# Flamingo-gated attention with a mixture of experts: the bank, order and lag of the expert stage's chunks

### Which function is being tuned?

```python
def ffn(x, gate_w, gate_b, We1, be1, We2, be2, We3, be3, ws1, bs1, ws2, bs2, ws3, bs3):
    xf = x.reshape(-1, 128)                      # 2048 tokens
    orig = softmax(xf @ gate_w.T)                # 16 experts
    scores = orig + gate_b
    # the 2 best of 4 groups (by the sum of a group's 2 best), in them the 2 best experts
    combine = (one_hot(idx, 16) * weights[..., None]).sum(1)
    h = silu(xf @ We1 + be1) * (xf @ We3 + be3)  # INTER = 64 per expert
    y = einsum("te,ted->td", combine, h @ We2 + be2)
    z = (silu(xf @ ws1 + bs1) * (xf @ ws3 + bs3)) @ ws2 + bs2
    return y + z

x = x + tanh(g_xattn[0]) * attention(layernorm(x), ctx, ctx)
x = x + tanh(g_ffn[0]) * ffn(layernorm(x), ...)
```

### Which lines change?

The diff changes only the order, the banks and the lags of the expert stage. The third gate chunk (`EXTRA`) goes to the two banks of `bank_st`. The transposed weights (`ps_ct`) get a bank of `bank_st`, and the last logits go to `bank_ot` and are made in four pieces at steps 8, 9, 12, 13. Two products of VectorE move ahead of the last pieces of the first routing. The second routing starts two steps later and takes six steps. The down products start later and trail the gate chunks by five (before, by two), and the transposes of weights and outputs move with them.

```diff
--- before.py
+++ after.py
@@ -75,14 +75,16 @@
 STAT_GROUPS = ((0, 1), (1, 2), (2, 3), (3, 4), (4, 5), (5, 6), (6, 8))
 WARM_UP = 20
 SLOTS = 2
+EXTRA = 2
 U_BUFS = 13
 H_BUFS = 4
 CB_BUFS = 6
-LAG = 2
+LAG = 5
 DRAIN = 4
-WEIGHTS_AT = (3, 4, 16, 17)
-OUT_AT = (14, 20, 29)
-DOWNS = (0,) * 4 + (1,) * 5 + (2, 4, 6, 8, 10, 12)
+WEIGHTS_AT = (5, 6, 20, 21)
+OUT_AT = (15, 23, 32)
+DOWNS = (0,) * 4 + (1,) * 6 + (2, 4, 6, 8)
+LOGITS_AT = (8, 9, 12, 13)
 NB1 = 2 * CH + 1
 
 
@@ -131,6 +133,11 @@
     c[:, C_LOWER:C_END] = (np.tril(np.ones((GROUPS, GROUPS)), -1)
                            - (KEEP_GROUPS - 0.5) * np.eye(GROUPS)).reshape(-1)
     return c
+
+
+def sums_of(c):
+
+    return SLOTS if c == EXTRA else c % SLOTS
 
 
 def expert_of(c):
@@ -248,11 +255,12 @@
         ps_xt = bank_t2[:, 0, SEQ:2 * SEQ]
         ps_xt_last = bank_st[:, 1, :]
         ps_logit = bank_t2[:, 0, SEQ:SEQ + TPB * E].rearrange("p (n e) -> p n e", e=E)
-        ps_logit_last = bank_st[:, 1, 0:PT * E].rearrange("p (n e) -> p n e", e=E)
+        ps_logit_last = bank_ot[:, 0, 0:PT * E].rearrange("p (n e) -> p n e", e=E)
         ps_w = bank_ot[:, 0, 0:E + NB1]
-        ps_h = [[bank_s[:, 0, :], bank_s[:, 1, :]], [bank_t[:, 0, :], bank_t2[:, 0, :]]]
+        ps_h = [[bank_s[:, 0, :], bank_s[:, 1, :]], [bank_t[:, 0, :], bank_t2[:, 0, :]],
+                [bank_st[:, 0, :], bank_st[:, 1, :]]]
         ps_y = [bank_av[:, 0, :], bank_st[:, 0, :]]
-        ps_yt, ps_ct = bank_ot[:, 0, :], bank_ot[0:C_SETS * E, 0, :]
+        ps_yt, ps_ct = bank_ot[:, 0, :], bank_st[0:C_SETS * E, 1, :]
 
 
         x0_in, xr_in, c0_in, cr_in, cst_in, gl_in = (
@@ -690,7 +698,7 @@
                 if part == 0:
                     dve.wait_ge(logit_out, EARLY_LOGITS)
                 else:
-                    dve.wait_ge(logit_done, EARLY_LOGITS + 1)
+                    dve.wait_ge(logit_done, EARLY_LOGITS + len(LOGITS_AT))
                 v.tensor_reduce(shift[:, n], here, AX_X, ALU.max, negate=True).then_inc(soft_step, 1)
                 dve.wait_ge(soft_step, past + 1)
                 v.tensor_tensor(shifted[:, n, :], here, shift[:, n].unsqueeze(2).to_broadcast([P, PT, E]),
@@ -931,6 +939,7 @@
 
             def gated(c):
                 k, slot = expert_of(c), c % SLOTS
+                sums = ps_h[sums_of(c)][1]
                 old = c - U_BUFS
                 if old >= 0:
                     if expert_of(old) == RCH:
@@ -939,7 +948,7 @@
                         dve.wait_ge(hid_done, routed_before(old) + 1)
                 dve.wait_ge(h3_done, c + 1)
                 dve.wait_ge(silu_done, c + 1)
-                v.scalar_tensor_tensor(u[:, c % U_BUFS, :], ps_h[slot][1], bcol[:, CH + k:CH + k + 1],
+                v.scalar_tensor_tensor(u[:, c % U_BUFS, :], sums, bcol[:, CH + k:CH + k + 1],
                                        s1[:, slot, :], ALU.add, ALU.mult).then_inc(u_done, 1)
 
             def finish(g):
@@ -956,33 +965,34 @@
             unit_pair_out(B - 1, 1)
             choose(0, 4)
             choose(0, 5)
+            gated(0)
+            gated(1)
             choose(0, 6)
-            gated(0)
+            gated(2)
             choose(0, 7)
-            gated(1)
+            gated(3)
             unit_pair_out(B - 1, 3)
-            gated(2)
-            gated(3)
             for t in range(DRAIN, CHUNKS + LAG):
                 if t < CHUNKS:
                     gated(t)
-                if t == 4:
+                if t == 5:
                     tile_stats_2(EARLY)
-                if t == 5:
                     merge_stats_2(EARLY)
                     variance_2(EARLY)
                 if t == 6:
                     shift_2(EARLY)
-                if t == 7:
+                if t == 8:
                     low(EARLY - 1)
-                if t == 10:
+                if t == 11:
                     low(EARLY)
-                if t == 11:
+                if t == 13:
                     softmax_start(1)
                     softmax_end(1)
-                if 12 <= t < 16:
-                    choose(1, 2 * t - 24)
-                    choose(1, 2 * t - 23)
+                if 14 <= t < 18:
+                    choose(1, t - 14)
+                if t in (18, 19):
+                    choose(1, 2 * t - 32)
+                    choose(1, 2 * t - 31)
                 if t - 1 in OUT_AT:
                     finish(OUT_AT.index(t - 1))
             finish(NG - 1)
@@ -1097,7 +1107,7 @@
                 k, slot = expert_of(c), c % SLOTS
                 act.wait_ge(h1_done, c + 1)
                 wait(act, u_done, c - SLOTS + 1)
-                s.activation(s1[:, slot, :], ps_h[slot][0], ACT.Silu, bias=bcol[:, k:k + 1]).then_inc(silu_done, 1)
+                s.activation(s1[:, slot, :], ps_h[sums_of(c)][0], ACT.Silu, bias=bcol[:, k:k + 1]).then_inc(silu_done, 1)
 
             def weights_out(g):
                 act.wait_ge(ct_done, g + 1)
@@ -1121,18 +1131,17 @@
             outputs(B - 1, 3)
             for c in range(1, DRAIN):
                 gate(c)
-            weights_out(0)
             for t in range(DRAIN, CHUNKS + LAG):
                 if t < CHUNKS:
                     gate(t)
-                if t == 5:
+                if t == 6:
                     normalised(EARLY - 1)
-                if t == 7:
+                if t == 8:
                     high(EARLY - 1)
                     normalised(EARLY)
-                if t == 10:
+                if t == 11:
                     high(EARLY)
-                if t == 11:
+                if t == 13:
                     softmax_exp(1)
                 if t in WEIGHTS_AT:
                     weights_out(WEIGHTS_AT.index(t))
@@ -1251,7 +1260,7 @@
                 first, last_b = STAT_GROUPS[group]
                 pe.wait_ge(xh_ready, group + 1)
                 if group >= EARLY - 1:
-                    pe.wait_ge(exp_done, 2 * UNITS)
+                    pe.wait_ge(ct_ready, 4)
                     wait(pe, xtl_ready, EARLY * (group - EARLY + 1))
                 target = xt_target(group)
                 for n in range(TPB * (last_b - first)):
@@ -1271,9 +1280,13 @@
                     last = logits(TPB * k + n, ps_logit[:, n, :])
                 last.then_inc(logit_done, 1)
 
-            def last_logits():
-                pe.wait_ge(xtl_ready, len(STAT_GROUPS))
-                for n in range(*PARTS[1]):
+            def late_logits(k):
+
+                first = PARTS[1][0] + TPB * k
+                pe.wait_ge(xtl_ready, min(first // TPB + 1, len(STAT_GROUPS)))
+                if k == 0:
+                    pe.wait_ge(o_read, 2 * B)
+                for n in range(first, first + TPB):
                     last = logits(n, ps_logit_last[:, n - PARTS[1][0], :])
                 last.then_inc(logit_done, 1)
 
@@ -1343,18 +1356,21 @@
 
             def weights_t(g):
                 pe.wait_ge(cc_ready, g // 2 + 1)
-                pe.wait_ge(o_read, 2 * B)
+                wait(pe, u_done, EXTRA + 1 if g == 0 else 0)
+                wait(pe, xtl_ready, len(STAT_GROUPS) if g == 2 else 0)
                 wait(pe, ct_ready, 2 * g)
-                wait(pe, out_ready, sum(at < WEIGHTS_AT[g] for at in OUT_AT))
                 for n in range(GT):
                     last = transpose(ps_ct[:, n * P:(n + 1) * P], ccat[:, GT * g + n, :, :].rearrange("p c e -> p (c e)"),
                                      ident)
                 last.then_inc(ct_done, 1)
 
             def hidden(c, parts=(0, 1)):
-                g, k, slot = c // CH, expert_of(c), c % SLOTS
+                g, k, slot = c // CH, expert_of(c), sums_of(c)
                 tokens = slice(TG * g, TG * (g + 1))
-                wait(pe, u_done, c - SLOTS + 1)
+                if c == EXTRA:
+                    pe.wait_ge(exp_done, 2 * UNITS)
+                else:
+                    wait(pe, u_done, 1 if c == EXTRA + SLOTS else c - SLOTS + 1)
                 if c == 0 and 0 in parts:
                     pe.wait_ge(w_ready, 2)
                     pe.wait_ge(max_done, 2 * UNITS)
@@ -1379,7 +1395,7 @@
                 if i == 0:
                     wait(pe, y_out, g - 1)
                 if c == CH:
-                    pe.wait_ge(exp_done, 2 * UNITS)
+                    pe.wait_ge(silu_done, EXTRA + 1)
                 if k == RCH:
                     pe.wait_ge(u_done, c + 1)
                     source = u[:, c % U_BUFS, :]
@@ -1394,7 +1410,7 @@
             def y_transposed(g):
                 pe.wait_ge(y_out, g + 1)
                 wait(pe, out_ready, g)
-                pe.wait_ge(ct_ready, 2 * NG if g == NG - 1 else 2 * sum(at <= OUT_AT[g] for at in WEIGHTS_AT))
+                pe.wait_ge(logit_ready, 2)
                 for n in range(GT):
                     last = transpose(ps_yt[:, n * P:(n + 1) * P], yT[:, n * P:(n + 1) * P], ident)
                 last.then_inc(yt_done, 1)
@@ -1416,16 +1432,15 @@
             hidden(2)
             outputs(B - 1, 3)
             hidden(3)
```

(9 more changed lines are left out.)

### What does the profiler show before the change?

One profiled execution on the slowest core, in us unless ns is written; L12 is line 12 of the kernel. 1 busy time (PEld: TensorE's weight loads), 2 busy tenths in 40 slices (PEclk: granted clock), 3 DMA queues, 4 the chain that ended last, 5 costly groups with the idle time before them and its releaser, 6 DMA issues.

```text
span 240.1 us, 6344 instructions
## 1 busy us (share of the span) xinstructions
PE 216.9 (90%) x2413; PEld 144.1 (60%) x2413; DVE 171.8 (72%) x416; ACT 141.5 (59%) x224; POOL 115.4 (48%) x185
## 2 busy tenths in 40 slices
PE   8668799999999999999889969999995999999993
PEld 2335565666666666666565647867663666666661
DVE  6998799999999899997997675545699134333331
ACT  3234889888979789787896745835231442333321
POOL 2773366676675756754133000394642334564640
PEclk9999999999999999999999979997999799999999
DMA  6990000000000000000000000777700196960101
GB/s 194 278 246 4 4 3 4 5 3 3 4 3 0 3 3 4 3 1 4 3 3 3 0 3 5 201 160 182 168 0 0 49 226 152 237 136 0 44 0 44
DMA packets 17096, 14.30 MB, mean 60 GB/s; under 512 B 5017, under 2 KB 12780, under 8 KB 17068
## 3 DMA queue, kind: packets, MB, share of 16 engines
q1 hardware_dynamic: 16774, 13.48, 23.5%
q10 hardware_dynamic: 294, 0.44, 0.5%
HBM read 12.73 MB, written 1.18 MB: 58 GB/s over the span
## 4 chain that ended last, share of the span: by engine, by line
PE 52%; DVE 35%; issue 8%; ACT 2%; DMA 1%; POOL 1%; DVEq 0%; ACTq 0%; POOLq 0%
DVE negmax L623 14%; PE bank_av L1392 6%; PE bank_st L1392 5%; PE bank_s L1158 3%; PE bank_s L1369 3%; PE bank_t L1369 3%; PE bank_s L1371 3%; PE bank_s L1370 3%; PE bank_t L1370 3%; PE bank_t L1371 3%; PE bank_av L1226 3%; PE bank_t L1171 3%; PE bank_t L1199 2%; DVE q2T L616 2%; DVE u L942 2%
## 5 line engine op out<-in xcount | busy, mean ns | idle before, releaser
L623 DVE TENSOR_REDUCE negmax<-bank_s 128x6 f32<-128x768 f32 x64 | 60.8, 950 | 5.9 <-PE bank_s L1187 5.1
L549 POOL TENSOR_TENSOR hid<-u,cb 128x512 f32<-128x512 f32 x32 | 40.8, 1286 | 38.6 <-DVE u L942 33.0
L1016 ACT ACTIVATE prob<-bank_st 128x768 f32<-128x768 f32 x64 | 52.1, 814 | 11.4 <-PE bank_st L1215 10.3
L1010 ACT COPY qkT<-bank_t 128x1024 bf16<-128x1024 bf16 x32 | 32.3, 1009 | 6.9 <-PE bank_t L1171 6.9
L942 DVE SCALAR_TENSOR_TENSOR u<-bank_t,bcol,s 128x512 f32<-128x512 f32 x18 | 13.5, 750 | 21.1 <-ACT s L1100 21.1
L1158 PE MATMUL bank_s<-maskb 64*128 64x128 bf16 x256 | 18.4, 219 | 11.0 <-DVE negmax L623 9.0
L942 DVE SCALAR_TENSOR_TENSOR u<-bank_s,bcol,s 128x512 f32<-128x512 f32 x18 | 13.5, 750 | 19.5 <-ACT s L1100 19.4
L1100 ACT ACTIVATE s<-bank_t,bcol 128x512 f32<-128x512 f32 x18 | 12.4, 688 | 25.6 <-PE bank_t L1371 25.6
L1100 ACT ACTIVATE s<-bank_s,bcol 128x512 f32<-128x512 f32 x18 | 12.4, 687 | 22.4 <-PE bank_s L1371 22.3
L468 POOL TENSOR_SCALAR qcat<-negmax 128x8 bf16<-128x8 f32 x28 | 6.5, 233 | 35.9 <-DVE negmax L630 35.9
L1158 PEld LDWEIGHTS bank_s<-maskb 64*128 64x128 bf16 x256 | 8.3, 94 | 25.2 <-issue 22.8
(11 more groups left out here) (176 smaller groups left out, 530.7 us busy)
## 6 DMA issues: line engine op xcount, KB each, us to landing
cb<-combine_scratch SPq DMA_DIRECT2D x32, 256.0 KB, 5.7
w<-We_in SPq DMA_DIRECT2D x3, 512.0 KB, 4.3
y_out<-w SPq DMA_DIRECT2D x4, 256.0 KB, 4.5
xs<-x_in SPq DMA_DIRECT2D x1, 896.0 KB, 6.7
cs<-ctx_in SPq DMA_DIRECT2D x1, 896.0 KB, 9.4
maskf<-masks_in ACTq DMA_DIRECT2D x1, 320.0 KB, 4.2
w<-ws_in SPq DMA_DIRECT2D x3, 64.0 KB, 3.8
xs<-x_in SPq DMA_DIRECT2D x1, 128.0 KB, 2.9
```

The source lines that it names most:

```text
L549: g.tensor_tensor(hid[:, r % H_BUFS, :], u[:, c % U_BUFS, :], cb[:, part % CB_BUFS, r % CB_STEP, :], ALU.mult).then_inc(hid_done, 1)
L623: v.tensor_reduce(negmax[:, j % 2, 2 * a:2 * a + 2, :], bank_s[:, :, 0:3 * P].rearrange("p h (n s) -> p h n s", s=P), AX_X, ALU.max, negat ...
L1010: s.copy(qkT[:, j, :, :], ps_t).then_inc(qk_ready, 1)
L1016: s.activation(prob[:, j % 2, 2 * a:2 * a + 2, :], bank_st[:, :, 0:3 * P], ACT.Exp).then_inc(exp_done, 1)
```

### How fast was the old version?

| what | before |
|---|---|
| time, median of 3 runs | 240.53 us (240.38 to 240.88) |
| profiled execution, its own time | 241.91 us |
| profiled execution, span | 240.1 us |
| TensorE matmuls busy | 216.9 us (90%) |
| VectorE busy | 171.8 us (72%) |
| ScalarE busy | 141.5 us (59%) |
| GpSimd busy | 115.4 us (48%) |

### What did the forecast say?

TensorE was taken to set the expert stage's pace: 1.84 + 2.62 + 3 x 1.7 = 9.6 us lost, less 4.2 given back and 0.2 for small waits, net 5.2; predicted 235.3 us, range 233.0 to 238.0.

### Did it help?

The kernel now needs 1.4% less time.

| | before | after |
|---|---|---|
| time, median | 240.48 us (240.38 to 240.88) | 237.21 us (236.99 to 237.65) |
| ratio | | 0.9863 (95%: 0.9844 to 0.9882) |
| profiled execution, its own time and span | 241.91 us, 240.1 us | 237.65 us, 235.9 us |
| mean granted clock over the span | 0.979 | 0.996 |

A forecast was written before the change was run, and what follows sets the result against it.

The forecast's parts named there:

- The third gate chunk gets free banks, so its wait goes, and the half clock behind it: Expert stage, third gate chunk: its 1.84 us wait for VectorE's first product goes; half clock behind it priced at 1.7 us.
- its three: The only three waits of TensorE that the forecast counted in the expert stage, from 142 us on.
- The logits in pieces save the half clock behind the block: Behind the block of 24 logit products: the half-clock stretch, priced at 1.7 us, should go with the logits in four pieces.
- The second routing ends near 187 us, and TensorE waits about 2.5 us for it: Transposes of the weights: routing starts about 171.5, ends near 187; TensorE arrives near 184.5 and waits about 2.5 us again.
- 1.7 us of half clock behind that wait: Behind the wait at the weights' transposes: TensorE pays 1.7 us at half clock, part of the 4.2 us given back.
- The lead should hold to the end: After the second routing: the number of products is the same, so the net 5.2 us should last to the end.
- 3 x 1.7 = 5.1 us of half clock: Expert stage before the change: three stretches at 1.2 GHz, behind two waits and the logit block, priced at 1.7 us each.
- the 0.2 allowed: Gate chunks that run with hardly any down products between them: 0.2 us allowed for small waits.
- The slower way that the prediction named: Later groups' down products held up 6 us by combine weights, bare gate chunks paced by ScalarE and VectorE: about 241.5 us; slower 0.07.

### Why was the prediction right in its direction and range, and too large in its size?

**The main cause.** TensorE no longer falls to 1.2 GHz in the expert stage. In the profile before it did three times, for 4.7 us in all; in the profile after, not once until its work was done. The old kernel with all its waits, but with idle products that kept TensorE busy during two of them, took 0.9875 of its former time (0.9816 to 0.9934), where the change gave 0.9863 (0.9844 to 0.9882). Its profiled span was 2.8 us shorter, and the two stretches that were gone from it had been priced at 2.9. Its two executions with the highest mean clock (0.996 and 0.997) had spans of 235.7 and 235.8 us, the changed kernel's spans are 235.2 to 235.9. The waits themselves nearly cancel: 4.46 us before, 3.98 after, without the one at the end of the last output that both have. They cancel in sum only: one wait of 1.84 us went, and three new ones came.

Two things stay open. One of the changed kernel's four executions had a mean clock of 0.986, with a span of 235.5 us; it has no trace, so where its clock fell, and why it lost so little by it, isn't known. And with the third chunk's banks and the logits' pieces both undone the kernel took 0.9996 of before (0.996 to 1.0032) though its mean clocks were mostly near 0.99.

The Trainium skill, page "TensorE: Matmul & The Clock Gate", section "Why this matters for your kernels", advises against gaps between bursts of products; the runs agree in kind, as half clock followed waits of 1.8 and 2.6 us, and add that it also followed a block of 24 small products in which TensorE did not stand at all.

**The third gate chunk gets free banks, so its wait goes, and the half clock behind it: right.** The wait had ended at 141.47 us, a little ahead of the 142 from which the forecast counts its three. The chunk now starts at 139.73 us without a wait. With this part alone undone the time was 239.73 us against 237.21 (0.9945 of before against 0.9863); in executions with a mean clock of 0.997 the span was 2.1 us longer, so the wait is real time, and in the profiled one, with half clock behind the wait, another 1.1. But it is worth this only with the rest: added alone to the old kernel it brought nothing (1.0029 of before, 0.9984 to 1.0074), because TensorE then stood 2.0 us at the transposes of the first group's weights, in a bank from which VectorE had not yet read the attention's output. The changed kernel gives the weights a bank of their own and a later step; which of the two makes the third chunk's banks pay was not tried.

**The logits in pieces save the half clock behind the block: right.** It cost 1.77 us in the profile before; the forecast had 1.7. With the block put back into the changed kernel, the clock of TensorE fell to 0.50 behind it again and the median was 238.77 us; the one execution with a mean clock of 0.997 took 237.34. In another kernel with the block, the one with the third chunk's banks undone too, the clock stayed up behind it in the profiled execution (1.00), so the block doesn't always bring the fall.

**The second routing ends near 187 us, and TensorE waits about 2.5 us for it: right, with its sizes a bit off.** The routing's last instruction ended at 187.39 us. TensorE came to the transposes of the weights at 185.45 rather than 184.5, and the wait was 2.00. VectorE is the limit there, idle for only 0.5 us from 171 to 187: with the pieces of the routing in pairs they ended 1.0 us earlier, and TensorE waited 1.85 and 0.97 us for VectorE's products in their stead, with no gain (0.9884 of before, 0.9803 to 0.9965). Part of its time is waiting for GpSimd: in the routing, instructions of 0.2 to 0.3 us with two inputs from SBUF took 1.17 and 1.44 us in the changed kernel while GpSimd multiplied (171.43 to 172.72 and 174.78 to 176.08 us):

```profile
171.62 1.17 DVE L743 TENSOR_TENSOR minmax<-wide 128x64 f32<-128x64 f32 x1
172.72 0.21 DVE L744 TENSOR_TENSOR minmax<-wide 128x64 f32<-128x64 f32 x1
...
174.78 1.44 DVE L759 TENSOR_TENSOR rank<-narrow 128x128 f32<-128x128 f32 x1
```

The Trainium skill, page "SBUF — State Buffer", section "Who interferes with whom", says that such an instruction contends with a GpSimd instruction that reads SBUF; the trace agrees.

**1.7 us of half clock behind that wait: wrong, in the change's favour.** The transposes behind it took 0.63 us, not 1.03, and the granted clock from 185 to 190 us was 1.00 where it had been 0.66. A wait of 2.00 us in that place was never followed by half clock in the five profiles that have it; the old one of 2.62 was. That the shorter wait is the reason isn't shown, since at the third chunk a wait of 1.8 us was followed by half clock in one profile and not in another.

**"The lead should hold to the end": wrong, this step failed.** The forecast took it that nothing behind the routing would cost any of the lead. At the transposes of the third group's weights the changed kernel was four gate chunks and one down product ahead (6.46 us at 0.233 us a pass and 0.86 a down product) and 1.53 us behind in time, 4.9 us in all, and 6.5 with the half clock that only the old one paid behind that point. At the end of the spans it was 4.2. In between TensorE waited 0.65 us for GpSimd's first product of the third group, whose weights landed late, and 1.04 us for VectorE, and with the overlap lost the passes behind came 0.93 and 1.30 us later, 2.2 of the 2.3 us. VectorE had stood 5.19 us for the output buffer:

```profile
204.07 0.75 DVE L957 SCALAR_TENSOR_TENSOR w<-bank_ot,tg,xs 128x512 f32<-128x512 f32 x1 [5.19 <-DMA y_out<-w]
```

The first group's output is issued on SyncE's queue behind the third group's eight loads of combine weights, at 196.67 us, and its data were ready at 179.56. With the two swapped, both waits vanished and the rest of the span was 1.8 us shorter. Of that, 1.3 us are this stand. The other 0.5, the wait for GpSimd, go with a sooner landing of the weights, which the order doesn't explain: two other variants of the changed kernel, with the old order, didn't have that wait either.

**The sum: the half clock was over-priced and the base mis-read.** The forecast took 3 x 1.7 = 5.1 us of half clock; the stretches measured 1.34, 1.77 and 1.58, 4.7 in all. It read them from a profiled execution of 241.91 us and subtracted from the median of 240.53, which is 1.4 us less, about one stretch. Which stretch the shorter executions lack isn't known, as they have no trace, and the mean clock tells it only roughly: the old kernel had spans of 238.4 to 238.7 us at 0.986, 238.5 to 240.5 at 0.979, 241.2 to 241.4 at 0.972, and once 236.8 at 0.993. Its median isn't fixed either; beside the other kernels it was 240.99 to 241.47. The changed kernel's profiled execution lies only 0.4 us above its median, and so the profiled spans differ by 4.2 us where the medians differ by 3.3. On the spans the account nearly closes: to the 5.2 us forecast come 1.7 for the half clock that was not paid and 0.5 for the shorter wait, and 0.4 go for the smaller stretches, 0.35 for a later start that was no part of the change, and 2.3 for the late stops and the 0.29 us wait beyond the 0.2 allowed. That leaves 4.3 to 4.4, for 4.2 measured. The third wait's half clock, which didn't come, hid most of what the late waits cost, and that was luck.

**The slower way that the prediction named** (a late fetch of the combine weights holds up the later groups by 6 us) exists, but cost 0.65 us of wait, 0.93 with the overlap.

### What carries over to other kernels?

Look at the clock line of the profile ahead of the list of waits: here three sevens in it stood for 4.7 us, more than the whole gain, and the waits of 1.84 and 2.62 us cost another 1.34 and 1.58 by the half clock behind them. Price such a stretch by its frequency too: compare the profiled execution's own time and mean clock with the median before subtracting from the median. A bank freed at one place helps only if the next user of a shared bank is freed with it, so follow TensorE's order to the next wait; and when the lag between stages grows, look at what stands ahead of the small transfers in the DMA queue.

### What did the runs show of the hardware that was not expected?

- TensorE fell from 2.4 to 1.2 GHz without having stood still just before, behind 24 products of 16 columns over 2.6 us (granted clock 0.50 from 166 to 168 us), and not behind the same products in four groups of six between large ones.
- It is not the same in each execution. A stand of 1.8 us was followed by half clock in the profile of one kernel (0.66 from 140 to 144 us) and by full clock in that of another (1.00 from 141 to 145), and so was the block of logits (0.50 and 1.00). The old kernel's executions had mean clocks of 0.972 to 0.993 and spans from 241.4 to 236.8 us, and 15 of them with the same 0.979 had spans from 238.5 to 240.5.
- Seventeen bf16 products that nobody reads, 0.22 us each, put into two waits, made the old kernel 1.25% faster (0.9875, 0.9816 to 0.9934).
